# Eight cores, six gated layers: the queries' cosine product read from PSUM, with three engines' orders moved and matmuls added ahead

## The chip, the cores and the metric

The kernel runs on the 8 cores of one Trainium2 chip, two cores to each of four sequences. The cores don't talk to each other. The metric is the device time in microseconds of the slowest core. The median of three runs of the kernel before is 512.37 us (510.5 to 516.39).

## The reference, cut to what matters

```
xn = layernorm(x)                                   # x: 4 x 512 x 128
s  = attention(xn)                                  # 16 heads of 8, whole sequence ("layer 0")
y  = xn
for i in range(6):                                  # the stack
    t = shift_tokens(y)                             # upper 64 channels from the token before
    q, k, v = split(t @ Wqkv[i])                    # 16 heads of 64
    q, k = l2norm(q) * qs, l2norm(k) * ks
    q = q * cos * scale + rotate_half(q) * sin * scale
    k = k * cos / scale + rotate_half(k) * sin / scale
    y = local_attention(q, k, v) @ Wo[i] + y        # windows of 32, each sees itself and the one before
    y = (a * gelu(gate)) @ W2[i] + y                # a, gate from layernorm(shift_tokens(y)) @ W1[i]
out = x + s * silu(y)
```

## The kernel before, in words

A core owns 288 tokens of its sequence and works on up to 14 windows of 32 tokens, channels on the partitions. Nearly all of it is float32; layer 0 takes its scores from bf16 pieces. The program has two stages: layer 0 (to about 92 us in the profile), and the six layers of the stack.

**Layer 0** on TensorE is 36 tiles of scores (`l0_tile`; 512 columns each), whose row maxima VectorE reduces (L1201), and behind them 32 units of exponentials and their products with V (`l0_unit`, `l0_pv`). The first tile waits for a chain of DMAs (`a_st`, `a_qst`), after the stack's first queries, keys, values and norms have been done.

**The stack** is cut into 12 parts (two per layer: windows up to 8, windows from 8 on) and each part into two items (head pairs 0 to 3 and 4 to 7): 24 items. Every engine runs an order written out by hand (`ORDER`): one string for each of four slots in turn, slot i being the stretch in which item i is scored. A mark with a `+` is the step of the next slot's item, taken early. In slot i the engines also project item i+1 (queries Q, keys K, values V, norms N), put out item i-1 (O0, O1), and in even slots project and normalise the part just finished (Y, C, A; y, ce, L, d), in odd slots run its gated hidden layer (H0 to H2, D; g0 to g2; G0 to G2, z).

The steps that matter here:

- Q (`query`) writes the four 128-row queries into PSUM banks 0 and 1 (`bQ`). ScalarE copies them with a scale into SBUF (`project`, L747: `qE`) and then writes their squares (`squares`, L755). POOL multiplies `qE` by the sine (`sine`, L1249: uq, uk), VectorE multiplies it by the cosine (`cosine`, L974: cq, ck), shuffles POOL's result (`swap`, L983: hq, hk), and POOL adds the two (`join`, L1258: jq, jk).
- The values' matmuls (`value`: Va, Vb) reuse the queries' PSUM banks, so they wait until ScalarE has read the queries twice (`q_ev`, `sq_ok[0]`). The norms (Na, Nb) come behind them on TensorE; VectorE's step n has six instructions in four pieces (L990 transposes the norms' sums, L996; then L912, L915, L918; then L1002 writes `rk_row`), with ScalarE's two of `roots` in the middle. POOL's W (`outer`, L1268) makes from `rk_row` the weights that VectorE's w0 and w1 (L1013) multiply the scores by.
- T0 and T1 (`turned`, L1043) empty the output banks, which the next scores (S0, S1) overwrite.
- G0 (`gated`, L1098) empties the PSUM bank that H2 writes. z (L1110 to L1118) gives the layer's result, on which the next part's Q waits.

VectorE's order in the odd slots begins with G0, G1, T1, G2, w0, z; the last four pieces of n stand at the end of the even slot ahead of it. In every slot the pieces of one engine run strictly in the order written.

Of the kernel before, what the change touches and what calls it, by code (L numbers as in the profile page):

```python
# [16 lines left out]
W = 32  # L17
# [4 lines left out]
NPAR = 5 + 2 * HN  # L22
# [19 lines left out]
GP = PAIRS // 2  # L42
# [22 lines left out]
    ACT=("E1 Z v ce L r",  # L65
         "G g0 g1 g2 X E0 q sq k sk E1 v r k+ sk+ q+ sq+ E0+ E1+",
         "v ce L r",
         "G g0 g1 g2 X Z E0 q sq k sk E1 v r k+ sk+ q+ sq+ E0+"),
    DVE=("T1 w0 cq w1 y t0 t1 hq hk d d d d n n ck s s T0+ n n n n",
# [3 lines left out]
    POOL=("n0 n1 uq uk jq jk n0+ W",  # L73
          "uq uk jq n1 jk W n0+",
          "n1 uq uk jq jk W n0+",
# [11 lines left out]
def gated_stack_kernel(nc, x, wq0, wl0, wk0, wv0, vec0, wog0, qkv, wo, par, w1, w2,  # L87
# [5 lines left out]
    with ctx:  # L93
# [144 lines left out]
        def need(eng, s, n):  # L238

            if n > 0:  # L240
                eng.wait_ge(s, n)


        def place(i):
            part, g = i // 2, i % 2
            return part, g, i % 2, *windows(part)
# [128 lines left out]
        def _(pe):  # L375
# [25 lines left out]
            def halves(a, b, half):  # L401

                middle = (a + b + 1) // 2
                return range(middle, b) if half else range(a, middle)
# [21 lines left out]
            def value(i, half):  # L426
                part, g, _, ka, _, e = place(i)
                pe.wait_ge(q_ev, i + 1)
                pe.wait_ge(sq_ok[0], i + 1)
                for w in halves(ka, e, half):  # L430
                    for pp in range(2):
                        for hh in range(2):
                            r = 64 * pp + 32 * hh
                            o = mm(bQ[r:r + 32, 128 * (w - ka):128 * (w - ka) + 128].rearrange("p (k c) -> p k c", k=2),
                                   xa[:, W * w:W * w + W], slab[:, part // 2 % 2, GP * g + pp:GP * g + GP:2, 2, 64 * hh:64 * hh + 64])
                if half:
                    o.then_inc(v_mm, 1)

            def norms(i, t):
                part, g, _, ka, _, e = place(i)  # L440
                n = (e - ka) * W
                pe.wait_ge(k_ev, i + 1)
                for k in range(2):
                    pe.wait_ge(sq_ok[k], i + 1)
                for p in range(2):
                    for pp in range(2):
                        o = mm(bK[64 * pp:64 * pp + 64, 0:n], sums_to[2 * t + p], (sqq, sqk)[t][:, 2 * p + pp, 0:n],
                               start=t + p == 0, stop=t + p == 2)
                if t:
                    o.then_inc(ss_mm, 1)  # L450
# [214 lines left out]
            def l0_weigh(n):  # L665
                l0_unit(n)
                if n >= 4 and n % 4 >= 2:
                    l0_pv(n // 4 - 1, n % 4 - 2)
# [3 lines left out]
            pe.wait_ge(a_k3, 48)  # L672
            for t in range(2):
                norms(0, t)
            pe.wait_ge(a_st[0], 32)
            pe.wait_ge(a_qst[0], 48)
            pe.wait_ge(init_a, 5)
            for n in range(len(turns)):
                g, j = turns[n]
                if n == MT:  # L680
                    pe.wait_ge(a_st[1], 32)
                    pe.wait_ge(a_qst[1], 48)
                if j == MT:
                    l0_maxima(n)
                else:
                    l0_tile(n)
                    if g == 1 and j >= MT - EARLY:
                        l0_weigh(j - MT + EARLY)
                    elif g >= 2 and j:
                        l0_weigh(8 * (g - 2) + j - 1 + EARLY)  # L690
            for n in range(16 + EARLY, 32):
                l0_weigh(n)
            l0_pv(7, 0)
# [17 lines left out]
        def _(act):  # L711
# [29 lines left out]
            def project(i, t):  # L741
                part, _, _, ka, _, e = place(i)
                n, src = (e - ka) * W, (bQ, bK)[t].rearrange("p (k t) -> p k t", k=GP)
                act.wait_ge((q_mm, k_mm)[t], i + 1)
                need(act, cos_ok[t], i)
                need(act, u_ok[t], i)
                act.activation((qE, kE)[t][:, :, 0:n], src[:, :, 0:n], ACT.Identity,  # L747
                               scale=scale(part // 2, t)).then_inc((q_ev, k_ev)[t], 1)
# [125 lines left out]
        def _(v):  # L874
# [91 lines left out]


            def cosine(i, t):
                _, g, par, ka, _, e = place(i)
                n = (e - ka) * W  # L970
                v.wait_ge((q_ev, k_ev)[t], i + 1)
                need(v, s_mm, 2 * i - 2)
                dst = qr[par][:, :, 0:n] if t == 0 else kr[g][:, :, W * ka:W * e]
                v.tensor_tensor(dst, (qE, kE)[t][:, :, 0:n],  # L974
                                rot_sb[:, 2 * t:2 * t + 1, W * ka:W * e].broadcast_to([128, GP, n]), ALU.mult).then_inc(cos_ok[t], 1)

            SWAP = [(i + 16) % 32 for i in range(32)]

# [416 lines left out]
```

## Time and profile before

| | before |
|---|---|
| median of the runs | 512.37 us |
| the profiled execution: its time, the span of its slowest core (6) | 513.48 us, 511.3 us |
| spans of the eight cores | 498.0 to 511.3 us |
| busy: PE, DVE, ACT, POOL | 83%, 75%, 53%, 54% |
| chain that ended last: PE, DVE, issue, ACT, DMA | 40%, 37%, 11%, 7%, 4% |
| mean granted TensorE clock, core 6 and core 5 | 0.925 and 0.958 |

Times in the rows below are microseconds from the start of the core's span. In a row of the timeline the first number is the start, the second the length (with xN, of N instructions merged), and the bracket the engine's idle time ahead of it, with what ended it. Float32 matmuls are recorded twice each. POOL's lengths are rough.

### The profile page before, as it was taken

The numbers are of one execution on the slowest core, as the hardware profiler recorded it, in microseconds if no ns is written. First come the engines' busy times: TensorE is split into PE (matmuls) and PEld (weight loads), VectorE is DVE, ScalarE is ACT, GpSimd is POOL, SyncE is SP. The second block draws the span as 40 slices with busy tenths as digits, with TensorE's granted clock in tenths as the row PEclk, the third lists the DMA queues.
The fourth block names the chain that finished last, engine by engine and source line by source line (L and its number), as shares of the span: only waits on it lengthen the run. The fifth ranks groups of instructions, "written<-read, shape, count | busy, mean of one in ns | idle before, by whom it ended". The sixth has DMA issues, their size and how long they took to land.

```text
span 511.3 us, 20864 instructions; the slowest of 8 cores (498.0 to 511.3 us)
## 1 busy us (share of the span) xinstructions
PE 423.6 (83%) x8861; PEld 320.2 (63%) x8861; DVE 382.0 (75%) x870; ACT 272.5 (53%) x824; POOL 274.0 (54%) x183
## 2 busy tenths in 40 slices
PE   3845988968988979987988889889888888987895
PEld 1610324757766768766767677677666767776674
DVE  5659673586978965988958979779787897769843
ACT  3210456717666535666635675466645557565533
POOL 6442002457738736737729657377573955549510
PEclk9975599978999968999979999899999989999889
DMA  7753000110111101111111121011211112000000
GB/s 175 168 103 113 1 2 2 33 32 19 51 44 31 48 19 32 49 44 38 41 32 35 37 68 49 21 45 35 71 48 33 38 30 71 18 3 3 3 3 12
DMA packets 20267, 21.72 MB, mean 42 GB/s; under 512 B 2033, under 2 KB 18720, under 8 KB 20128
## 3 DMA queue, kind: packets, MB, share of 16 engines
q1 hardware_dynamic: 19960, 19.74, 14.3%
q8 instruction: 70, 1.15, 1.0%
q10 hardware_dynamic: 216, 0.66, 0.8%
q14 instruction: 21, 0.17, 0.1%
HBM read 18.67 MB, written 0.52 MB: 38 GB/s over the span
## 4 chain that ended last, share of the span: by engine, by line
PE 40%; DVE 37%; issue 11%; ACT 7%; DMA 4%; POOL 1%; SPq 0%; DVEq 0%; ACTq 0%
PE PS L377 39%; ACT temps L770 4%; DVE temps L983 3%; DVE root_t L915 3%; DVE root_t L912 3%; DVE kr L974 3%; DVE qr L974 2%; DVE mx L1201 2%; DVE temps L1023 2%; DVE temps L1013 2%; DVE oT L1043 2%; DVE rk_row L1002 2%; DMA kst<-oT 2%; DVE ss_t L990 2%; DMA kst<-kst 1%
## 5 line engine op out<-in xcount | busy, mean ns | idle before, releaser
L1249 POOL TENSOR_TENSOR temps<-temps,rot_sb 128x768 f32<-128x768 f32 (+5 forms) x48 | 100.0, 2104 | 79.6 <-ACT temps L747 79.6
L770 ACT ACTIVATE temps<-temps,low 128x64 f32<-128x64 f32 x256 | 85.6, 339 | 42.7 <-DVE low L1016 42.7
L377 PE MATMUL PS<-V,temps 32*32 32x64 f32 x4064 | 71.4, 217 | 12.8 <-DVE temps L1023 11.3
L377 PE MATMUL PS<-xa,slab 128*128 128x192 f32 (+5 forms) x384 | 77.2, 354 | 4.0 <-DVE xa L1050 1.8
L377 PEld LDWEIGHTS PS<-V,temps 32*32 32x32 f32 x4064 | 60.6, 106 | 29.3 <-DVE temps L1023 15.9
L747 ACT ACTIVATE temps<-PS,par_all 128x768 f32<-128x768 f32 (+5 forms) x48 | 42.0, 874 | 63.5 <-PE PS L377 47.5
L377 PEld LDWEIGHTS PS<-xa,slab 128*128 128x128 f32 x384 | 66.1, 206 | 9.3 <-DVE V L954 3.1
L1258 POOL TENSOR_TENSOR kr<-kr,temps 128x768 f32<-128x768 f32 (+5 forms) x24 | 41.8, 1743 | 35.9 <-DVE kr L974 29.2
L1258 POOL TENSOR_TENSOR qr<-qr,temps 128x768 f32<-128x768 f32 (+5 forms) x24 | 43.0, 1790 | 23.0 <-DVE temps L983 23.0
L1277 POOL TENSOR_TENSOR oT<-oT,rd_row 128x384 f32<-128x384 f32 (+4 forms) x48 | 46.5, 979 | 9.4 <-DVE rd_row L1035 9.2
L770 ACT ACTIVATION_READ_ACCUMULATOR temps<-temps,low 128x1 f32 x256 | 48.9, 191 | 0.0
L377 PE MATMUL PS<-xc,w_sb 128*128 128x192 f32 (+9 forms) x144 | 31.6, 345 | 20.5 <-DVE hid L1098 15.7
L1268 POOL TENSOR_TENSOR weights<-rk_row,rn 128x768 f32<-128x768 f32 (+4 forms) x24 | 32.0, 1333 | 27.9 <-DVE rk_row L1002 27.9
L983 DVE STREAM_SHUFFLE temps<-temps 128x768 f32<-128x768 f32 (+5 forms) x48 | 46.5, 993 | 0.0
L974 DVE TENSOR_TENSOR qr<-temps,rot_sb 128x768 f32<-128x768 f32 (+5 forms) x24 | 30.3, 1264 | 19.5 <-ACT temps L747 19.5
L377 PE MATMUL PS<-kr,qr 64*32 64x64 f32 (+1 forms) x2048 | 43.8, 236 | 0.8 <-POOL kr L1258 0.7
L377 PEld LDWEIGHTS PS<-kr,qr 64*32 64x32 f32 x2048 | 35.3, 119 | 9.7 <-issue 8.3
L377 PE MATMUL PS<-temps,const_sb 128*64 128x192 f32 (+5 forms) x384 | 38.3, 332 | 1.8 <-DMA kst<-oT 1.4
L755 ACT ACTIVATE temps<-PS 128x768 f32<-128x768 f32 (+5 forms) x48 | 37.4, 780 | 1.6 <-issue 1.6
L377 PE MATMUL PS<-slab,xa 128*32 128x128 f32 x1104 | 35.2, 274 | 2.5 <-ACT temps L755 2.5
L377 PEld LDWEIGHTS PS<-xc,w_sb 128*128 128x128 f32 (+1 forms) x144 | 21.4, 185 | 25.4 <-issue 22.1
L1013 DVE TENSOR_TENSOR temps<-PS,weights 128x384 f32<-128x384 f32 (+4 forms) x48 | 24.3, 506 | 16.1 <-PE PS L377 13.4
(124 smaller groups left out, 724.5 us busy)
## 6 DMA issues: line engine op xcount, KB each, us to landing
slab<-qkv SPq DMA_DIRECT2D x40, 192.0 KB, 2.3
wo_sb<-wo SPq DMA_DIRECT2D x10, 256.0 KB, 2.9
w_sb<-w SPq DMA_DIRECT2D x6, 341.0 KB
slab<-qkv SPq DMA_DIRECT2D x1, 1536.0 KB, 10.6
rot_sb<-rot SPq DMA_DIRECT2D x1, 896.0 KB, 12.3
w_sb<-w SPq DMA_DIRECT2D x6, 128.0 KB
kst<-kst SPq DMA_DIRECT2D x2, 288.0 KB
wo_sb<-wo SPq DMA_DIRECT2D x1, 512.0 KB, 5.1
```

The source lines that it names most:

```text
L377: return pe.matmul(o, l, r, start=start, stop=stop, **k)
L747: act.activation((qE, kE)[t][:, :, 0:n], src[:, :, 0:n], ACT.Identity, scale=scale(part // 2, t)).then_inc((q_ev, k_ev)[t], 1)
L755: act.activation((sqq, sqk)[t][:, :, 0:n], src[:, :, 0:n], ACT.Square).then_inc(sq_ok[t], 1)
L770: n = act.activation(seg, seg, ACT.Exp, bias=low[:, par, p, w:w + 1], scale=-1.0, accum_out=psums[:, par, p, w:w + 1])
L912: v.tensor_tensor(t, a, r, ALU.mult).then_inc(s, 1)
L974: v.tensor_tensor(dst, (qE, kE)[t][:, :, 0:n], rot_sb[:, 2 * t:2 * t + 1, W * ka:W * e].broadcast_to([128, GP, n]), ALU.mult).then_inc(cos ...
L983: v.stream_shuffle(a, a, SWAP).then_inc(sh_ok[t], 1)
L1013: v.tensor_tensor(mine, bank(4 + p)[:, 0:64 * nq].rearrange("p (w c) -> p w c", c=64), weights[:, p, 0:nq, :], ALU.mult).then_inc(x_ok, 1)
L1249: pool.tensor_tensor((uq, uk)[t][:, :, 0:n], (qE, kE)[t][:, :, 0:n], rot_sb[:, 2 * t + 1:2 * t + 2, W * ka:W * e].broadcast_to([128, GP, n ...
L1258: pool.tensor_tensor(r, r, (uq, uk)[t][:, :, 0:n], ALU.add).then_inc(r_ok[t], 1)
L1268: pool.tensor_tensor(weights[:, :, 0:nq, :], rows, rn[:, par, 0:2, qa - ka:e - ka].unsqueeze(3).broadcast_to([128, 2, nq, 2 * W]), ALU.mul ...
L1277: pool.tensor_tensor(a, a, rd_row[:, par, p, 0:nq].rearrange("p w c -> p (w c)").unsqueeze(1).broadcast_to([128, 2, W * nq]), ALU.mult).th ...
```

## The change: one product's source, three orders, and added matmuls

`cosine` for the queries no longer multiplies ScalarE's copy in SBUF. It is one `scalar_tensor_tensor` that reads the queries in PSUM, multiplies by the scale (a column of `par_all`) and by the cosine. It waits for `sq_ok[0]`, that is, for ScalarE's copy and squares of the same banks, where it waited for the copy alone (`q_ev`); the values' matmuls wait for it (`cos_ok[0]`), and ScalarE's next copy into `qE` does not any more. ScalarE's copy stays: POOL's sine product reads it. The keys' product is as before.

In the orders, ScalarE's ce stands ahead of v in the even slots; VectorE's G0 moves from the head of the odd slots to the end of the even slots, ahead of the last four pieces of n; and T0 moves ahead of the same four pieces at the end of the odd slots. On TensorE six matmuls of 256 columns, whose result nobody reads, are put behind the first norms, and one of 128 columns behind each tile of layer 0 that has no unit behind it in the first two groups (15 of them).

```diff
-    ACT=("E1 Z v ce L r",
+    ACT=("E1 Z ce v L r",
          "G g0 g1 g2 X E0 q sq k sk E1 v r k+ sk+ q+ sq+ E0+ E1+",
-         "v ce L r",
+         "ce v L r",
          "G g0 g1 g2 X Z E0 q sq k sk E1 v r k+ sk+ q+ sq+ E0+"),
-    DVE=("T1 w0 cq w1 y t0 t1 hq hk d d d d n n ck s s T0+ n n n n",
-         "G0 G1 T1 G2 w0 z w1 cq t0 u hq n n hk ck t1 n n n n T0+ s s",
-         "T1 w0 cq w1 y t0 t1 hq hk d d d d n n ck s s T0+ n n n n",
-         "G0 G1 T1 G2 w0 z w1 cq t0 hq n n hk ck t1 n n n n T0+ s s"),
+    DVE=("T1 w0 cq w1 y t0 t1 hq hk d d d d n n ck s s T0+ G0+ n n n n",
+         "G1 T1 G2 w0 z w1 cq t0 u hq n n hk ck t1 T0+ n n n n s s",
+         "T1 w0 cq w1 y t0 t1 hq hk d d d d n n ck s s T0+ G0+ n n n n",
+         "G1 T1 G2 w0 z w1 cq t0 hq n n hk ck t1 T0+ n n n n s s"),
...
                 pe.wait_ge(q_ev, i + 1)
                 pe.wait_ge(sq_ok[0], i + 1)
+                pe.wait_ge(cos_ok[0], i + 1)
...
             for t in range(2):
                 norms(0, t)
+            for _ in range(6):
+                mm(bank(3)[:, 0:256], centre, const_sb[:, 0:256])
             pe.wait_ge(a_st[0], 32)
...
                     elif g >= 2 and j:
                         l0_weigh(8 * (g - 2) + j - 1 + EARLY)
+                    elif g < 2:
+                        mm(bank(3)[:, 0:128], centre, ident)
...
                 act.wait_ge((q_mm, k_mm)[t], i + 1)
-                need(act, cos_ok[t], i)
+                if t:
+                    need(act, cos_ok[t], i)
                 need(act, u_ok[t], i)
...
             def cosine(i, t):
-                _, g, par, ka, _, e = place(i)
+                part, g, par, ka, _, e = place(i)
                 n = (e - ka) * W
-                v.wait_ge((q_ev, k_ev)[t], i + 1)
+                v.wait_ge((sq_ok[0], k_ev)[t], i + 1)
                 need(v, s_mm, 2 * i - 2)
-                dst = qr[par][:, :, 0:n] if t == 0 else kr[g][:, :, W * ka:W * e]
-                v.tensor_tensor(dst, (qE, kE)[t][:, :, 0:n],
-                                rot_sb[:, 2 * t:2 * t + 1, W * ka:W * e].broadcast_to([128, GP, n]), ALU.mult).then_inc(cos_ok[t], 1)
+                turn_by = rot_sb[:, 2 * t:2 * t + 1, W * ka:W * e].broadcast_to([128, GP, n])
+                if t == 0:
+                    scale = par_all[:, NPAR * (part // 2):NPAR * (part // 2) + 1]
+                    v.scalar_tensor_tensor(qr[par][:, :, 0:n], bQ.rearrange("p (k t) -> p k t", k=GP)[:, :, 0:n], scale, turn_by,
+                                           ALU.mult, ALU.mult).then_inc(cos_ok[t], 1)
+                else:
+                    v.tensor_tensor(kr[g][:, :, W * ka:W * e], kE[:, :, 0:n], turn_by, ALU.mult).then_inc(cos_ok[t], 1)
```

## Rows read from the trace of the kernel before

**Rows 1.** Spans of the cores: span, mean granted TensorE clock.
```profile
core 0: 508.0 us, clock 0.933
...
core 6: 511.3 us, clock 0.925
```

**Rows 2.** Slot 13 to slot 14 (start of w0) on cores 0, 1: engines' busy times, PEclk.
```profile
317.10:338.30 21.20, 20.00 (x325) 17.46 (x325) 12.35 (x29) 11.15 (x28) 10.22 (x7) 0.76 0.10 30
...
315.10:332.30 17.20, 15.29 (x325) 13.19 (x325) 12.87 (x30) 11.06 (x28) 10.91 (x7) 1.00 0.13 37
```

**Rows 3.** Timeline, start of odd slot 7: gelu, G0 and G1, W, H2, z.
```profile
220.04 0.81 ACT L820 ACTIVATE hid<-PS,hbias 128x192 f32<-128x192 f32 x2
...
222.04 0.70 DVE L1098 SCALAR_TENSOR_TENSOR hid<-PS,hbias,hid 128x192 f32<-128x192 f32 x2
...
222.20 1.48 POOL L1268 TENSOR_TENSOR weights<-rk_row,rn 128x768 f32<-128x768 f32 x1 [1.23 <-DVE rk_row L1002]
...
222.56 0.85 PE L377 MATMUL PS<-xc,w_sb 128*85 128x192 f32 x4 [1.37 <-DVE hid L1098]
...
225.73 0.42 DVE L1110 SCALAR_TENSOR_TENSOR xa<-PS,par_all,xT 64x192 f32<-64x192 f32 x1
```

**Rows 4.** Timeline, end of odd slot 7: sq, cq, sines, Va and Vb, n, jq.
```profile
229.47 0.80 ACT L755 ACTIVATE temps<-PS 128x768 f32<-128x768 f32 x1
...
229.60 0.96 DVE L974 TENSOR_TENSOR qr<-temps,rot_sb 128x768 f32<-128x768 f32 x1 [1.15 <-ACT temps L747]
...
229.65 4.38 POOL L1249 TENSOR_TENSOR temps<-temps,rot_sb 128x768 f32<-128x768 f32 x2 [5.02 <-ACT temps L747]
...
230.42 1.65 PE L377 MATMUL PS<-slab,xa 128*32 128x128 f32 x48 [0.48 <-ACT temps L755]
...
233.57 0.38 DVE L990 STREAM_TRANSPOSE ss_t<-PS 128x192 f32<-128x192 f32 x1 [0.23 <-PE PS L377]
...
233.99 1.85 DVE L996 TENSOR_SCALAR root_a<-ss_t 128x24 f32<-128x24 f32 x1
...
233.99 1.80 POOL L1258 TENSOR_TENSOR qr<-qr,temps 128x768 f32<-128x768 f32 x1
```

**Rows 5.** VectorE's groups by shape: count, busy us, mean ns; all read PSUM.
```profile
L1013 DVE TENSOR_TENSOR temps<-PS,weights 128x384 f32<-128x384 f32 x28 | 15.5, 553 | 8.0 <-PE PS L377 6.7 <-POOL weights L1268 1.2
...
L1075 DVE SCALAR_TENSOR_TENSOR xc<-PS,par_all,rstd 128x192 f32<-128x192 f32 x7 | 2.9, 410 | 0.0
...
L1013 DVE TENSOR_TENSOR temps<-PS,weights 128x192 f32<-128x192 f32 x8 | 2.8, 347 | 1.2 <-PE PS L377 1.1
```

**Rows 6.** Timeline: cosines in slots 0, 17 (keys) and 18, POOL's sines.
```profile
94.08 2.42 DVE L974 TENSOR_TENSOR qr<-temps,rot_sb 128x1024 f32<-128x1024 f32 x1
...
400.31 1.62 DVE L974 TENSOR_TENSOR kr<-temps,rot_sb 128x768 f32<-128x768 f32 x1
...
407.81 2.52 DVE L974 TENSOR_TENSOR qr<-temps,rot_sb 128x768 f32<-128x768 f32 x1
...
407.70 4.30 POOL L1249 TENSOR_TENSOR temps<-temps,rot_sb 128x768 f32<-128x768 f32 x2
```

**Rows 7.** Timeline, TensorE: the first matmul of S0 in slot 8.
```profile
241.91 0.30 PE L377 MATMUL PS<-mask_sb,ident 32*128 32x320 bf16 x1 [0.59 <-DVE oT L1043]
```

**Rows 8.** Layer 0: TensorE's timeline, and two stretches (busy times, PEclk).
```profile
34.33 2.60 PE L377 MATMUL PS<-kst,slab 96*128 96x512 bf16 x5 [4.74 <-DMA kst<-kst]
...
16.48 6.44 PE L377 MATMUL PS<-xa,slab 128*128 128x256 f32 x16 [1.59 <-DVE V L954]
...
58.80 1.19 PE L377 MATMUL PS<-temps 128*32 128x288 f32 x8
...
64.30 0.69 PE L377 MATMUL PS<-temps 128*32 128x288 f32 x8
...
34.00:50.00 16.00, 9.56 (x22) 1.79 (x22) 14.65 (x33) 0.46 (x2) 4.03 (x2) 0.50 0.33 94
50.00:62.00 12.00, 10.55 (x46) 3.52 (x46) 7.08 (x17) 5.21 (x8) 0.00 (x0) 0.50 0.00 1
```

## Prediction

> **What bounds the kernel now.** I read the spans of the cores first: they differ by up to 13 us for the same work, and the slow ones have the lower clock [rows 1]. Two cores side by side in the same slot say why: core 1 passes slot 13 to 14 in 17.20 us with the clock at 1.00, core 0 in 21.20 at 0.76 [rows 2]. So part of the time is TensorE's clock. Then the chain that ended last, which is TensorE and VectorE in turn, and the timelines of single slots, to see who waits for whom. In an odd slot VectorE is never ahead for long: it waits for the second gelu, for z's matmuls, for ScalarE's copy of the queries, for POOL's sine, and for the norms. In an even slot it waits for almost nothing, and TensorE waits for it.
>
> A second thing sits in the rows: VectorE and POOL hold each other up. In slot 7 a step on 24 columns took 1.85 us, and ended when POOL's join, begun at the same moment, ended after 1.80 [rows 4]. The queries' cosine, 0.96 us when it starts first [rows 4], took 2.52 when POOL's sine had begun 0.11 us before it [rows 6]. Reads from PSUM of the same kind show means that grow evenly with the columns [rows 5], so I take them as free of this.
>
> **The cosine.** Its new length isn't in the trace. VectorE's product from PSUM takes 347 ns on 192 columns and 553 on 384, which is 1.07 ns a column; the three-operand form with a scale took 410 where the two-operand one took 347 [rows 5]. On 768 columns: 553 + 384 x 1.07 + 63 = 1.03 us. The bounds are 0.96 (the free product from SBUF) and 2.52 (if POOL still held it up as in slot 18 [rows 6]). I take 1.03, the nearest rows.
>
> In the odd slots (eleven project queries) cq starts today when the copy ends, 229.60, and will wait for the squares, which end at 230.27 [rows 4]: 0.67 us later, behind VectorE's wait of 1.15. Va follows the squares today by 0.15 us (230.42); it will follow cq: 230.27 + 0.03 + 1.03 + 0.15 = 231.5, **1.06 us later**. Nothing on TensorE covers that, as Va, the norms and VectorE's n run on end to end (n starts at 233.57 after waiting for them [rows 4]). Behind n on VectorE stand hk, ck, t1 and the whole tail. That is 11 x 1.06 = 11.7 us of loss, if nothing gives it back.
>
> Two things do. POOL's sines start with cq today and took 4.38 for two [rows 4]; without the cosine in their way I expect 2 x 1.8, the length of POOL's join of the same size. So jq starts about 0.75 earlier. n then comes 1.06 later, jq 0.75 earlier, and the 1.85 us step, all but 0.2 of it a wait for jq, nearly meets jq's end. For slot 7 I count n's second piece ending at 235.2 or earlier where it ended at 235.84, even before the next item.
>
> **G0 and T0.** Today G0 and G1 start at 222.04, behind the last pieces of n; the first gelu of the pair that starts at 220.04 and takes 0.81 is over by about 220.45 [rows 3]. G0 ahead of n frees H2's bank 1.6 us earlier; TensorE itself is free 1.37 us before H2's 222.56. n is pushed back by G0's 0.35 and a short wait for the gelu, but its first piece is held up by POOL's join there anyway, so that its end, and W behind it, move by some 0.1 (an estimate; the whole 0.45 is the other bound). W today ends at 223.68; w0 and its minimum (0.55 each, [rows 5]) then end at 224.9, and z starts at 225.0 instead of 225.73: **0.7 us earlier**, since W and VectorE's own work now bound it. What was a wait for H2 becomes a wait for W.
>
> T0 ahead of n at the odd slots' end: S0 waits 0.59 us for it in slot 8 [rows 7] and no longer will; n's end hardly moves, being held by POOL's join there too. In the slots of that kind (4, 8, 12, 16, 20) S0, S1, Y and y run without a gap on TensorE, so it carries over; I take 0.45. ce ahead of v: TensorE's norms stand in front of A and mostly cover it; 0, at most 0.3 a slot either way.
>
> **The sum by kinds of slots, at full clock.**
> - 3, 7, 11, 15, 19: slot 7 gives 0.7 - 1.06 + 1.6 = 1.25 us earlier; two of the five haven't the long wait in n; I take 0.8 each: -4.0.
> - 5, 9, 13, 17, 21: there POOL holds ck up (1.62 in slot 17 [rows 6], 0.96 free), by about 0.65: 0.7 + 0.65 - 1.06 is 0.3, from which I take T0's push: 0.1 each: -0.5. Slot 23 has G0 alone: -0.7.
> - 18 and 22: cq 2.52 to 1.03, which the exponentials and the next transposition wait for: -3.0. Slot 0: 2.42 on 1024 columns to 1.30 [rows 6]: -1.1.
> - T0: -2.2; the cosine in the other even slots, where y waits for TensorE anyway: -0.6.
>
> Together -12.1 us.
>
> **Layer 0's matmuls.** The first tile comes after 4.74 us without a matmul, and from there to 62 us the clock is 0.50 [rows 8]. Eight matmuls at 58.80 took 1.19, the same at 64.30 0.69. Six added ones cost at most 6 x 0.80 = 4.8 us, at the length of the first queries' matmuls of the same size (6.44 for eight [rows 8]), and lie in the wait of 4.74: nothing, or 0.1. The 15 small ones stand while VectorE's reductions fill 14.65 of 16 us. If the clock stays up, 10.55 us of matmuls between 50 and 62 shrink by 0.42, that is 4.4, of which the DMAs of the maxima give some back. I take -3.5, between 0 and -5. Against it: the row from 34 to 50 shows TensorE busy for 9.56 of 16 us at clock 0.50, and the clock did not rise. The Trainium skill (TensorE: Matmul & The Clock Gate, Part 1) says that the low clock is the default and that activity releases it; by that the small matmuls would have to be activity enough, and if they are not, the term is -0.5.
>
> **The clock in the stack.** In the odd slots TensorE's longest idle stretch, the 1.37 us before H2 [rows 3], nearly goes; a new one of about 1.5 comes before Va (0.48 today [rows 4]), with dense work on both sides. Core 6 is 3.3 us behind core 0 with the lower clock [rows 1]. I take -4, between +4 (one fall more) and -10.
>
> Sum: -12.1 - 3.5 - 4 = -19.6 on the profiled 513.48, 493.9. That execution lies 1.1 above the median of the runs, so **493 us**.
>
> **Rivals.**
> - *The clock falls at the new wait.* Place: TensorE idle before Va. Price: a slot with a fall is 4.0 us longer [rows 2]. Without the clock's own gain the rest makes 496.8; with four such slots on the slowest core it is no change, from six or seven on slower: 496.8 + 6 x 4 = 521. For it: idle TensorE is where the clock fell before. Against it: the longest idle stretch only moves, and busy rows stand on both sides. The Trainium skill (TensorE: Matmul & The Clock Gate, HAM oscillation) says that waits between bursts of matmuls throttle the engine again, which is this case.
> - *POOL doesn't give the 1.06 back.* Then ten odd slots lose 0.36 each instead of gaining 4.5 in all: 8.1 worse, 501; with layer 0 giving 0.5 alone and no clock gain 508, no change.
> - *All falls of the stack go.* The clock gives 10: 486 or less, with layer 0's -5 484.
> - *The cosine from PSUM is held up by POOL like the other.* Then slots 0, 18 and 22 give nothing: 497, inside the forecast's own range.
>
> **How the numbers follow.** The forecast (486 to 501) has 0.57; below 486 0.12; POOL not giving back, 501 to 507, 0.15; no change 0.09; the clock rival 0.07. About 1%, 5 us, is what a measurement of this kernel can tell from no change. So faster by more: 0.84, within: 0.09, slower: 0.07. The range, 483 to 508, leaves out the clock rival, half of no change and the far end of the gains.
>
> **What would show it.** Right: in the trace after, the queries' cosine near 1.03 us in every slot, two sines near 3.6 on 768 columns, n's L996 without its 1.85 us, H2 without its 1.37 of waiting for VectorE, Va about 1.1 us behind the squares, 1.00 as the clock between 50 and 62 us. Wrong: slots with the clock at 0.50 behind Va; n or ck still waiting for POOL's joins at the new times; w0 waiting for W by more than I counted.

## The result, and the profile after

The kernel after takes **488.55 us** in the median of four runs (487.48 to 489.8), the kernel before beside it 511.44: a ratio of 0.953 [0.945, 0.961]. The forecast was 493 us, between 483 and 508. The profiled execution took 488.58 us where that of before took 513.48. In some runs the cores of one die show a lower clock than the others; all times and ratios below leave these runs out, and of E2, E5 and E10, whose profiles are such runs, what the other cores show is read.

The kernel's lines are 5 to 10 higher after: the cosine of the queries is L982, that of the keys L985, n begins at L1000 and L1006, w0 is L1023, G is L1108, POOL's sine L1259, join L1268 and W L1278. First the cores (span, mean granted clock), which answer [rows 1]:

```profile
core 2: 480.4 us, clock 0.975
...
core 5: 486.8 us, clock 0.961
```

Slot 13 to 14 on core 5 (columns as in [rows 2]):

```profile
312.25:328.81 16.56, 15.20 (x352) 12.93 (x354) 11.53 (x30) 10.28 (x27) 9.46 (x7) 1.00 0.14 39
```

It takes 16.56 at a clock of 1.00, where before one core took 17.20 at 1.00 and another 21.20 at 0.76. So two things changed: the slot itself is shorter, and the falls of the clock are gone. To keep the two apart I use one number more, the **floor**. For each stretch (to the first w0 of slot 0, from each slot's first w0 to the next one's, and the tail) the shortest of the eight cores is taken, and these are summed: in the stack, what a core would need that meets no fall and no other delay. (In layer 0 and slot 0 every core has the low clock at some time, so there the floor still holds some of it.) The span of the slowest core less the floor is what falls and delays cost.

| | before | after | change | predicted |
|---|---|---|---|---|
| floor, layer 0 | 89.0 | 89.2 | +0.1 | -3.5 |
| floor, the stack | 403.9 | 388.6 | -15.3 | -12.1 |
| slowest core above the floor | 18.3 | 9.0 | -9.3 | -4 |
| span of the slowest core | 511.3 | 486.8 | -24.5 | -19.6 |

(The parts of a column are rounded one by one.) The total was 5 us off because one term missed and two others were too small; that the errors have opposite signs (+3.6 in layer 0, -3.2 in the stack, -5.3 for the clock) brought it nearer than its parts, and that is luck. Now the rows that the prediction asked for. The start of slot 7 on core 5 (timeline):

```profile
213.25 0.81 ACT L826 ACTIVATE hid<-PS,hbias 128x192 f32<-128x192 f32 x2
213.70 0.42 DVE L1108 SCALAR_TENSOR_TENSOR hid<-PS,hbias,hid 128x192 f32<-128x192 f32 x1
...
215.41 1.47 POOL L1278 TENSOR_TENSOR weights<-rk_row,rn 128x768 f32<-128x768 f32 x1 [1.23 <-DVE rk_row L1012]
...
216.99 0.56 DVE L1023 TENSOR_TENSOR temps<-PS,weights 128x384 f32<-128x384 f32 x1 [0.57 <-POOL weights L1278]
```

G0 runs 0.45 us after the start of the gelus. The wait of 1.37 before H2 is gone, and w0 now waits 0.57 for W, as the prediction said it would. The same slot's end:

```profile
221.91 0.80 ACT L761 ACTIVATE temps<-PS 128x768 f32<-128x768 f32 x1
222.09 3.62 POOL L1259 TENSOR_TENSOR temps<-temps,rot_sb 128x768 f32<-128x768 f32 x2 [4.25 <-ACT temps L753]
...
222.75 1.02 DVE L982 SCALAR_TENSOR_TENSOR qr<-PS,par_all,rot_sb 128x768 f32<-128x768 f32 x1 [1.85 <-ACT temps L761]
...
223.91 1.52 PE L377 MATMUL PS<-slab,xa 128*32 128x128 f32 x48 [1.53 <-DVE qr L982]
...
225.65 1.83 POOL L1268 TENSOR_TENSOR qr<-qr,temps 128x768 f32<-128x768 f32 x1
...
226.93 0.38 DVE L1000 STREAM_TRANSPOSE ss_t<-PS 128x192 f32<-128x192 f32 x1 [1.67 <-PE PS L377]
227.34 0.18 DVE L1006 TENSOR_SCALAR root_a<-ss_t 128x24 f32<-128x24 f32 x1
```

Against [rows 4]: Va starts 1.20 behind the end of the squares (it was 0.15), the two sines take 3.62 instead of 4.38, jq starts 3.74 behind the start of the squares instead of 4.52, and the step of 1.85 takes 0.18. New is that VectorE waits 1.67 for the norms. By shape, over the whole kernel (count, busy us, mean ns, idle before):

```profile
L982 DVE SCALAR_TENSOR_TENSOR qr<-PS,par_all,rot_sb 128x768 f32<-128x768 f32 x14 | 14.2, 1013 | 18.3 <-ACT temps L761 18.3
L985 DVE TENSOR_TENSOR kr<-temps,rot_sb 128x768 f32<-128x768 f32 x14 | 13.3, 952 | 0.0
...
L1006 DVE TENSOR_SCALAR root_a<-ss_t 128x24 f32<-128x24 f32 x14 | 2.9, 204 | 0.5
```

The cosine from PSUM takes 1.01 us where 1.03 was forecast, in slot 18 too (it was 2.52 there, [rows 6]). Where TensorE waited, in the groups of before and of after (count, busy, mean ns, idle before and for whom), the matmuls of the hidden layer (H from xc, D from hid) and of the values:

```profile
L377 PE MATMUL PS<-xc,w_sb 128*128 128x192 f32 (+9 forms) x144 | 31.6, 345 | 20.5 <-DVE hid L1098 15.7 <-DVE xc L1081 4.5
...
L377 PE MATMUL PS<-hid,w_sb 128*128 128x192 f32 (+9 forms) x72 | 16.9, 381 | 1.5 <-DVE hid L1098 1.5
```
```profile
L377 PE MATMUL PS<-xc,w_sb 128*128 128x192 f32 (+9 forms) x144 | 29.6, 329 | 9.3 <-DVE xc L1091 7.0 <-DVE hid L1108 1.8
...
L377 PE MATMUL PS<-slab,xa 128*32 128x128 f32 x1104 | 36.8, 283 | 16.7 <-DVE qr L982 16.7
...
L377 PE MATMUL PS<-hid,w_sb 128*128 128x192 f32 (+9 forms) x72 | 13.6, 325 | 7.5 <-DVE hid L1108 7.4
```

H2's wait for G0, 15.7 us, went to 1.8; a wait of 16.7 for the cosine came, at another place. But part of the old wait only moved on: D now waits 7.4 us for the gated tiles, where it waited 1.5, as G1 and G2 still stand behind n. It waits longest ahead of slot 5, 1.53 us on every core; on core 5 (timeline):

```profile
181.46 1.22 PE L377 MATMUL PS<-hid,w_sb 128*128 128x192 f32 x6 [1.53 <-DVE hid L1108]
```

Last, layer 0 (core 5; first the timeline, then the stretches of [rows 8]):

```profile
21.35 1.12 ACT L753 ACTIVATE temps<-PS,par_all 128x1024 f32<-128x1024 f32 x1 [8.80 <-PE PS L377]
21.43 2.82 ACTq L841 DMA_DIRECT2D slab<-scr_q  x6
...
24.30 1.02 ACT L761 ACTIVATE temps<-PS 128x1024 f32<-128x1024 f32 x1 [1.83 <-issue]
...
25.47 1.28 DVE L982 SCALAR_TENSOR_TENSOR qr<-PS,par_all,rot_sb 128x1024 f32<-128x1024 f32 x1 [5.53 <-ACT temps L761]
...
26.90 3.64 PE L377 MATMUL PS<-slab,xa 128*32 128x128 f32 x64 [2.13 <-DVE qr L982]
...
30.47 3.07 PE L377 MATMUL PS<-temps,const_sb 128*64 128x256 f32 x16
...
33.47 2.86 PE L377 MATMUL PS<-const_sb 128*128 128x256 f32 x12
...
36.16 0.38 PE L377 MATMUL PS<-kst,slab 96*128 96x512 bf16 x1
```
```profile
34.00:50.00 16.00, 11.66 (x59) 8.62 (x57) 13.24 (x31) 0.46 (x2) 4.03 (x2) 0.89 0.32 91
50.00:62.00 12.00, 10.59 (x42) 4.02 (x42) 7.80 (x19) 4.56 (x7) 0.00 (x0) 0.50 0.01 2
```

Here the change has its loss, as this core shows it. The first cosine waits for the squares, and on ScalarE these stand behind six DMA issues of 2.82 us. TensorE waits 2.13, its clock falls at 25.96, Va and the norms run at half speed, and the added matmuls now end where the first tile starts instead of lying in a wait.

### The profile page after: what moved, and what is told of

Read it like the earlier page. It is cut to its first block, busy times and chain, and to the rows that moved or that the text cites. A ratio compares the mean times of both kernels' runs of the same rounds, so it can differ in the third digit from the quotient of the medians.

```text
span 486.8 us, 20948 instructions; the slowest of 8 cores (480.4 to 486.8 us)
## 1 busy us (share of the span) xinstructions
PE 415.1 (85%) x8903; PEld 319.2 (66%) x8903; DVE 352.3 (72%) x870; ACT 272.0 (56%) x824; POOL 254.0 (52%) x183
## 4 chain that ended last, share of the span: by engine, by line
PE 38%; DVE 26%; issue 14%; ACT 11%; POOL 7%; DMA 1%; ACTq 1%; SPq 0%; DVEq 0%; POOLq 0%
PE PS L377 38%; ACT temps L776 7%; POOL weights L1278 4%; DVE temps L993 3%; DVE qr L982 2%; POOL kr L1268 2%; DVE mx L1211 2%; ACT temps L761 2%; DVE root_t L918 2%; DVE temps L1033 2%; DVE temps L1023 2%; DVE kr L985 1%; DVE low L1026 1%; POOL qr L1268 1%; DVE ss_t L1000 1%
## 5 line engine op out<-in xcount | busy, mean ns | idle before, releaser
L1259 POOL TENSOR_TENSOR temps<-temps,rot_sb 128x768 f32<-128x768 f32 (+5 forms) x48 | 83.3, 1754 | 65.3 <-ACT temps L753 65.3
L377 PE MATMUL PS<-xa,slab 128*128 128x192 f32 (+5 forms) x384 | 75.3, 348 | 6.2 <-DVE xa L1060 3.1
L377 PEld LDWEIGHTS PS<-xa,slab 128*128 128x128 f32 x384 | 64.5, 202 | 12.0 <-issue 8.6
L1268 POOL TENSOR_TENSOR kr<-kr,temps 128x768 f32<-128x768 f32 (+5 forms) x24 | 41.8, 1743 | 43.1 <-DVE kr L985 35.9
L1268 POOL TENSOR_TENSOR qr<-qr,temps 128x768 f32<-128x768 f32 (+5 forms) x24 | 42.9, 1788 | 26.9 <-DVE temps L993 26.8
L377 PE MATMUL PS<-slab,xa 128*32 128x128 f32 x1104 | 36.8, 283 | 16.7 <-DVE qr L982 16.7
L1278 POOL TENSOR_TENSOR weights<-rk_row,rn 128x768 f32<-128x768 f32 (+4 forms) x24 | 31.9, 1331 | 30.6 <-DVE rk_row L1012 30.6
L1287 POOL TENSOR_TENSOR oT<-oT,rd_row 128x384 f32<-128x384 f32 (+4 forms) x48 | 43.1, 908 | 5.8 <-DVE rd_row L1045 5.5
L982 DVE SCALAR_TENSOR_TENSOR qr<-PS,par_all,rot_sb 128x768 f32<-128x768 f32 (+5 forms) x24 | 23.5, 980 | 29.8 <-ACT temps L761 29.8
L377 PEld LDWEIGHTS PS<-slab,xa 128*32 128x32 f32 x1104 | 30.5, 113 | 20.8 <-issue 20.5
L377 PE MATMUL PS<-kr,qr 64*32 64x64 f32 (+1 forms) x2048 | 40.2, 225 | 0.7 <-POOL kr L1268 0.7
L377 PEld LDWEIGHTS PS<-kr,qr 64*32 64x32 f32 x2048 | 32.3, 111 | 8.6 <-issue 6.8
L1023 DVE TENSOR_TENSOR temps<-PS,weights 128x384 f32<-128x384 f32 (+4 forms) x48 | 24.4, 509 | 18.3 <-POOL weights L1278 10.5
L377 PE MATMUL PS<-xc,w_sb 128*128 128x192 f32 (+9 forms) x144 | 29.6, 329 | 9.3 <-DVE xc L1091 7.0
## 6 DMA issues: line engine op xcount, KB each, us to landing
slab<-qkv SPq DMA_DIRECT2D x1, 1536.0 KB, 11.6
```

Source lines behind the costliest of these rows:

```text
L377: return pe.matmul(o, l, r, start=start, stop=stop, **k)
L982: v.scalar_tensor_tensor(qr[par][:, :, 0:n], bQ.rearrange("p (k t) -> p k t", k=GP)[:, :, 0:n], scale, turn_by, ALU.mult, ALU.mult).then_i ...
L1023: v.tensor_tensor(mine, bank(4 + p)[:, 0:64 * nq].rearrange("p (w c) -> p w c", c=64), weights[:, p, 0:nq, :], ALU.mult).then_inc(x_ok, 1)
L1259: pool.tensor_tensor((uq, uk)[t][:, :, 0:n], (qE, kE)[t][:, :, 0:n], rot_sb[:, 2 * t + 1:2 * t + 2, W * ka:W * e].broadcast_to([128, GP, n ...
L1268: pool.tensor_tensor(r, r, (uq, uk)[t][:, :, 0:n], ALU.add).then_inc(r_ok[t], 1)
L1278: pool.tensor_tensor(weights[:, :, 0:nq, :], rows, rn[:, par, 0:2, qa - ka:e - ka].unsqueeze(3).broadcast_to([128, 2, nq, 2 * W]), ALU.mul ...
```

## The experiments

For every run: its times; span of the profiled execution (in brackets for E2, E5 and E10, see above); floor and the stack's part of it; TensorE's mean wait, over all cores, before Va in the eleven odd slots and before H0 to H2 (the longest in each slot); and the falls of the clock from 1.00 to 0.50 in the stack, counted over all cores by place: at the turn from an even to an odd slot (4.5 us before the odd slot's first w0 to 1 us behind it), in the middle of slots 18 and 22, elsewhere. Falls in slot 0, of which every core of every kernel has at least one, and those at the very end of the program are left out.

| | times | span | floor (stack) | Va | H | falls |
|---|---|---|---|---|---|---|
| before | 513.48 (profiled) | 511.3 | 493.0 (403.9) | 0.22 | 1.36 | 23, 6, 0 |
| after | 487.5 to 489.8 | 486.8 | 477.8 (388.6) | 1.20 | 0.43 | 0, 0, 4 |
| E1 no cosine | 492.2, 493.8 | 492.0 | 484.2 (395.4) | 0.23 | 0.47 | 0, 4, 6 |
| E2 cosine only | none | (512.2) | 488.3 (398.2) | 1.13 | 1.39 | 21, 0, 1 |
| E3 no added matmuls | 484.1 to 489.1 | 483.8 | 477.0 (387.9) | 1.19 | 0.44 | 0, 0, 2 |
| E4 waits only | 509.5 | 507.7 | 497.5 (407.0) | 2.14 | 0.46 | 0, 0, 29 |
| E5 squares first | 486.1 | (493.6) | 475.9 (388.4) | 1.19 | 0.40 | 0, 0, 1 |
| E6 shuffles first | 487.1 to 488.2 | 486.4 | 476.4 (386.8) | 1.19 | 0.43 | 0, 0, 5 |
| E7 G0 back | 504.9, 507.7 | 503.2 | 487.5 (397.7) | 1.10 | 1.53 | 30, 0, 1 |
| E8 = E5 + E6 | 485.5, 487.2 | 485.4 | 476.4 (386.6) | 1.23 | 0.43 | 0, 0, 2 |
| E9 = E8 - matmuls | 481.7, 483.4 | 480.9 | 474.2 (385.8) | 1.21 | 0.44 | 0, 0, 2 |
| E10 T0, ce back | 495.0 | (498.2) | 481.1 (391.7) | 1.19 | 0.25 | 0, 0, 7 |
| E11 after again | 488.2 to 490.3 | 486.5 | 478.4 (388.7) | 1.23 | 0.44 | 0, 0, 2 |

The kernel after has its four falls all in slot 5, on cores 0, 3, 5 and 7, 1.1 to 1.4 us behind the first w0: just outside the turn as it is counted here, and 1.5 to 1.8 us behind the end of D's wait of 1.53. These cores take 19.7 us for that slot and the others 16.9 to 17.1, and they are the four with the longest spans. So the turn is not wholly free of falls after the change. That D's wait is their cause is likely but not shown: the four other cores have the same wait and no fall.

**E1: the orders and the matmuls without the cosine.** The cosine is as before, with its wait for the copy and without Va's wait.

```diff
-                v.wait_ge((sq_ok[0], k_ev)[t], i + 1)
+                v.wait_ge((q_ev, k_ev)[t], i + 1)
...
-                if t == 0:
-                    ...
-                    v.scalar_tensor_tensor(qr[par][:, :, 0:n], bQ..., scale, turn_by, ALU.mult, ALU.mult)
-                else:
-                    v.tensor_tensor(kr[g][:, :, W * ka:W * e], kE[:, :, 0:n], turn_by, ALU.mult)
+                v.tensor_tensor(dst, (qE, kE)[t][:, :, 0:n], rot_sb[...], ALU.mult)
```

> The changed kernel without its cosine edit: the queries' product reads ScalarE's copy again, with the old waits; the new orders and the added matmuls stay. Theory P (the read from PSUM pays for its own wait by taking VectorE and POOL apart): the pairs of sines go back from 3.6 to 4.4 us, the products of slots 0, 18 and 22 to about 2.4, and the time is 6 to 10 us above the changed kernel's 488.5, near 496; the first tile of layer 0 comes about 2 us earlier than with the edit, which is in this sum. Rival O (the orders carry the gain, the edit's 1.06 us of waiting in eleven slots is a loss): 476 to 487, faster than the changed kernel.

Ratio 0.964 [0.952, 0.976]; the profiled execution took 493.78. Its cosine, by shape:

```profile
L978 DVE TENSOR_TENSOR qr<-temps,rot_sb 128x768 f32<-128x768 f32 x14 | 18.9, 1348 | 11.1 <-ACT temps L751 11.1
```

The mean is 1.35 us against 1.01. The cosine is worth 6.8 us of the stack's floor: 4.1 in slots 0, 18 and 22, 1.6 in the eleven odd slots from 1 to 21, the rest elsewhere. In the time it is some 5 us: theory P holds, at less than its 6 to 10. With it go the four falls in slots 18 and 22.

**E2: the cosine without the orders and the matmuls.** All strings of `ORDER` are as before; of them the two that count most:

```diff
-    DVE=("... ck s s T0+ G0+ n n n n",
-         "G1 T1 G2 w0 z w1 cq t0 u hq n n hk ck t1 T0+ n n n n s s",
+    DVE=("... ck s s T0+ n n n n",
+         "G0 G1 T1 G2 w0 z w1 cq t0 u hq n n hk ck t1 n n n n T0+ s s",
...
-            for _ in range(6):
-                mm(bank(3)[:, 0:256], centre, const_sb[:, 0:256])
...
-                    elif g < 2:
-                        mm(bank(3)[:, 0:128], centre, ident)
```

> The kernel before with the cosine edit alone; orders as before, no added matmuls. Theory P: 5 to 8 us below the 511.4 of before, 503 to 507, with H2 still waiting 1.2 to 2.2 us for G0 and the clock still falling in some odd slots. Rival O: 515 to 522, slower than before, since Va is 1.06 us later in eleven slots. Rival C (the calm clock of the stack comes from the edit, not from G0's place): near 497, with no falls in the stack.

There is no time that can be compared, so there is no ratio. The floor is 4.7 us under that of before, the stack's 5.7, near theory P's 5 to 8; TensorE's wait before H is still 1.39, and 21 falls are left at the turn, but none in the middle of slots 18 and 22. What calms the clock at the turn is in the orders, which is against rival C.

**E3: the kernel after without the 21 added matmuls.**

```diff
-            for _ in range(6):
-                mm(bank(3)[:, 0:256], centre, const_sb[:, 0:256])
...
-                    elif g < 2:
-                        mm(bank(3)[:, 0:128], centre, ident)
```

> The changed kernel without the added matmuls of layer 0. Theory L (they shorten layer 0 by 1 to 2 us from its first tile on, as the two traces show, and the late first tile comes from the cosine's wait for the first squares): 1 to 2 us above the changed kernel, 490, with the first tile near 34 us and the clock at 0.50 up to about 60 us. Rival F (the six matmuls ahead of the first tile are what makes it late): 486 to 488, with the first tile near 32 us.

Ratio 0.952 [0.943, 0.961], the same as with them. In the median of the cores the first tile comes at 32.4 us instead of 34.5, and in the mean of the cores the low clock between 20 us and slot 0 lasts 27 us instead of 18. The matmuls do hold the clock for longer, and cost about what that gives: rival F holds for the first tile, and theory L's gain of 1 to 2 us doesn't show.

**E4: the orders, the matmuls and the new waits, with the product still read from SBUF.** This is E1 with the kernel after's two waits (ScalarE's next copy still waits for the product, as in E1); against E1:

```diff
+                pe.wait_ge(cos_ok[0], i + 1)
...
-                v.wait_ge((q_ev, k_ev)[t], i + 1)
+                v.wait_ge((sq_ok[0], k_ev)[t], i + 1)
```

> The changed kernel with all its waits (the product waits for the squares, the values' matmuls wait for the product), but the product itself reads ScalarE's copy in SBUF, as before. Theory P: all of the cost and none of the pay: 8 to 12 us above the kernel without the edit, near 505, as n's second piece and the products still stand behind POOL. Rival W (the wait costs nothing, since VectorE waits in these slots anyway): the same as the kernel without the edit, within 2 us.

The profiled execution took 509.51, and the stack's floor is 11.6 us above E1's, 11.3 of it in the eleven odd slots. TensorE's first row of waits (us in total, times, longest), then, in the timeline, slot 7's sines, cosine and Va:

```profile
PE PS L377 <- DVE qr L979: 33.6, 15, 4.3
```
```profile
227.64 4.31 POOL L1254 TENSOR_TENSOR temps<-temps,rot_sb 128x768 f32<-128x768 f32 x2 [4.25 <-ACT temps L752]
228.29 1.96 DVE L979 TENSOR_TENSOR qr<-temps,rot_sb 128x768 f32<-128x768 f32 x1 [1.86 <-ACT temps L760]
...
230.40 1.52 PE L377 MATMUL PS<-slab,xa 128*32 128x128 f32 x48 [2.48 <-DVE qr L979]
```

The later cosine starts behind the sine's start and takes 1.96 here, 1.84 in the mean of its fourteen of this size. Theory P holds: reading PSUM is what makes the wait bearable. And here the prediction's first rival is seen at work: 29 falls, all in odd slots and 6.9 to 9.6 us behind their first w0, which is where Va waits (slot 7's Va comes 7.9 behind it).

**E5: layer 0's first squares ahead of the DMA issues.**

```diff
             project(0, 0)
+            squares(0, 0)
             act.wait_ge(a_scrq, 32)
...
-            squares(0, 0)
             project(0, 1)
```

> The kernel after the change, with one edit: ScalarE's squares of the first item in layer 0 stand ahead of the six DMA issues that follow its copy. Theory D: layer 0 gained nothing because the first cosine, which now waits for these squares, waits in fact for the six issues (2.8 us); then the first cosine starts about 2.8 us earlier, the first tile of layer 0 comes at about 32.5 us in the median of the cores (34.5 after the change, 32.1 before it), and the time falls by 1.5 to 2 us, to about 487. The rival: the loads that those issues start are needed so early that moving them back costs as much; then the first tile stays within 0.5 us of 34.5, or what follows it waits for the loads, and the time is unchanged.

On core 0:

```profile
22.33 1.02 ACT L761 ACTIVATE temps<-PS 128x1024 f32<-128x1024 f32 x1
...
23.49 1.28 DVE L982 SCALAR_TENSOR_TENSOR qr<-PS,par_all,rot_sb 128x1024 f32<-128x1024 f32 x1 [3.78 <-ACT temps L761]
...
24.92 1.95 PE L377 MATMUL PS<-slab,xa 128*32 128x128 f32 x64 [0.34 <-DVE qr L982]
...
26.80 1.95 PE L377 MATMUL PS<-temps,const_sb 128*64 128x256 f32 x16
```

TensorE's wait falls from 2.13 to 0.34, and the values and norms run at the full clock (1.95 and 1.95 for 3.64 and 3.07). The first tile comes at 32.0 in the median, 2.5 us earlier; the floor falls by 1.9. Theory D holds at that place; the first cosine itself came only 1.5 earlier. The floor's gain is not shown to last: to slot 0's first w0 the floor is 87.5 here and 89.2 in the kernel after, but 89.8 in E8, which has the same layer 0. The one time, 486.05, says no more than that the time isn't longer.

**E6: the keys' shuffles ahead of n in the odd slots.**

```diff
-"... cq t0 u hq n n hk ck t1 T0+ n n n n s s"
+"... cq t0 u hq hk n n ck t1 T0+ n n n n s s"
```

> The kernel after the change, with one edit: in the odd slots VectorE's shuffles of the keys (hk) stand ahead of the first two pieces of n instead of behind them. Theory N: since the values' matmuls wait for the cosine, n waits 1.4 to 1.9 us on TensorE's norms in each odd slot with nothing else to do, and this is now on the path; then the shuffles (about 0.7 us) fit into that wait, everything behind n on VectorE comes 0.7 us earlier in eleven slots, and the time falls by 5 to 8 us, to 481 to 484. The rival: what bounds the odd slots behind n is POOL (its join of the queries, then the keys' sines and W); then VectorE's steps move but W and w0 do not, and the floor of the odd slots changes by less than 0.2 us each, 2 us in all.

Ratio 0.953 [0.943, 0.963], no gain that the time shows. Slot 1 on core 0:

```profile
121.12 1.83 POOL L1268 TENSOR_TENSOR qr<-qr,temps 128x768 f32<-128x768 f32 x1
...
122.40 0.38 DVE L1000 STREAM_TRANSPOSE ss_t<-PS 128x192 f32<-128x192 f32 x1
...
122.92 1.94 DVE L985 TENSOR_TENSOR kr<-temps,rot_sb 128x768 f32<-128x768 f32 x1
```

n starts no sooner, as the norms bound it, but the shuffles fill its wait, and the keys' cosine behind it starts 0.9 us earlier in this slot, now beside POOL's join: 1.94, and 1.24 in the mean of 14, for 0.95. The eleven odd slots gain 3.1 us of the floor, mostly less the more the cosine is held up (slot 1, at 1.94, nothing; 17 and 21, at 1.40, 0.47 each; 3, where it stays free, 0.98), and the even slots give 1.2 back. Theory N's wait was real, its price was not: it had counted on VectorE's steps keeping their lengths.

**E7: G0 back at the head of the odd slots**, everything else as after.

```diff
-    DVE=("... ck s s T0+ G0+ n n n n",
-         "G1 T1 G2 w0 z ...",
+    DVE=("... ck s s T0+ n n n n",
+         "G0 G1 T1 G2 w0 z ...",
```

> The kernel after the change, with G0 back at the head of the odd slots, as before the change; the cosine, T0's place, ce's place and the added matmuls stay. Theory G: G0's early place removed TensorE's wait for H2 of 1.2 to 2.6 us, and with it the falls of the clock in the stack; then that wait is back, the low-clock time in the stack goes from about 10 us to over 25 in the mean of the cores, the stack's floor rises by 4 to 8 us, and the time is 495 to 502. The rival: it is T0 and ce that calm the clock and shorten the even slots; then the low-clock time stays near 10 us, the floor rises by under 3, and the time stays below 492.

The ratio is 0.989 [0.974, 1.003]: without this one mark of an order string the change can't be told from nothing by the time. Core 3, the start of slot 13 (timeline), and the stretches from slot 13's first w0 to slot 14's on core 7 and on core 3:

```profile
316.29 0.73 ACT L826 ACTIVATE hid<-PS,hbias 128x192 f32<-128x192 f32 x2
...
318.28 0.70 DVE L1108 SCALAR_TENSOR_TENSOR hid<-PS,hbias,hid 128x192 f32<-128x192 f32 x2
...
318.80 0.37 PE L377 MATMUL PS<-xc,w_sb 128*85 128x192 f32 x1 [1.78 <-DVE hid L1108]
```
```profile
316.26:333.43 17.17, 15.67 (x353) 13.43 (x357) 11.53 (x30) 11.10 (x28) 9.46 (x7) 1.00 0.13 38
...
320.62:341.84 21.22, 20.20 (x353) 17.61 (x357) 12.23 (x30) 11.09 (x28) 9.49 (x7) 0.77 0.10 31
```

TensorE waits 1.78 for H2's bank, the clock of this core falls at 320.18, and the slot costs 21.22 instead of 17.17, as in [rows 2]. G0's place is worth 9.1 us of the stack's floor and 30 falls; the span goes from 503.2 to 486.8 with it. Theory G holds, and even its upper end, 502, was too low.

**E8: E5 and E6 together**, both diffs above.

> Both edits at once: layer 0's first squares ahead of the six DMA issues, and the shuffles of the keys ahead of n in the odd slots. Theories D and N: the gains stand at different places and add up, some 480 (478 to 483). The rival, that POOL bounds the odd slots and the loads bound layer 0: 487 to 489, as after the change.

485.5 and 487.2 us, ratio 0.950 [0.936, 0.963]; floor 476.4. The gains don't add up: E6's alone is the same, and the 478 to 483 of theories D and N isn't reached.

**E9: E8 without the added matmuls**, so the diffs of E3, E5 and E6.

> The kernel after the change without the 21 added matmuls, with layer 0's first squares ahead of the DMA issues and the shuffles of the keys ahead of n. Theory: each of the three took 0 to 2 us off the floor by itself (0.8, 1.9 and 1.4), so that the floor comes to some 474 to 476 and the time of the undisturbed runs to 483 to 485, 3 to 5 us under the kernel after. The rival: the first tile of layer 0 then waits for its loads and the rest is not additive; the time is that of the kernel after, 487 to 489.

**This beats both kernels**: 481.7 and 483.4 us, ratio 0.938 [0.928, 0.947], where the kernel after on the same chip (E11) has 488.2 to 490.3. Its two ends in the list of cores:

```profile
core 1: 476.4 us, clock 0.964
...
core 3: 480.9 us, clock 0.950
```

The floor is 4.2 us under E11's, 2.9 of it in the stack. The low clock lasts longer in layer 0 than in the kernel after, which says again that the matmuls were not worth their time.

**E10: T0 and ce back**, everything else as after.

```diff
-    ACT=("E1 Z ce v L r",
+    ACT=("E1 Z v ce L r",
...
-         "G1 T1 G2 w0 z w1 cq t0 u hq n n hk ck t1 T0+ n n n n s s",
+         "G1 T1 G2 w0 z w1 cq t0 u hq n n hk ck t1 n n n n T0+ s s",
```

> The kernel after the change, with T0 behind the last four pieces of n in the odd slots and ce behind v in the even slots, as before the change; G0's early place, the cosine and the added matmuls stay. The prediction's theory: T0 is worth 0.45 us in each of slots 4, 8, 12, 16 and 20, so the floor rises by 2.2 us and the time is about 491. The rival, from the run with G0 back: T0 and ce together are worth 0.5 us at most, and the time stays within 1 us of the kernel after on the same chip.

The stack's floor is 3.0 above that of E11; the one time, 495.0, is longer than the 491 expected. So they count, by the floor near the forecast (2.2), though most of it shows in slots 3, 7, 11, 15 and 19 (1.8), less in the slots behind them (0.8), where the prediction put it. E2 and E7 differ by them and the matmuls, and by no more than 0.5 in the stack's floor: with G0 late they are worth little or nothing.

**E11: the kernel after once more.**

> The kernel after the change once more, unchanged, on the same chip as the two others, so that differences of 1 to 3 us are not read across chips. Expected: 487 to 490, the floor 477 to 478, and the low-clock time in the stack about 10 us in the mean of the cores.

It repeats: span 486.5, floor 478.4, no fall at the turn as counted; one core falls in slot 5 again.

## Why the prediction was right, and where it was not

- **The cosine's length: right.** 1.01 for 1.03, and free of POOL in every slot; slots 0, 18 and 22 give 4.1 by E1's floor, as summed.
- **Its place in the odd slots: the losses right, the refund too small.** Va comes 1.05 later behind the squares for the 1.06 forecast. E4 prices the waits at 11.3 us in the eleven slots, near the 11.7 of the sum, but partly by chance, since its cosine is also held up (1.84 in the mean). The step that failed is the term of -0.5 for slots 5, 9, 13, 17 and 21, which counted the wait as a loss and ck's 0.65 as nearly all of the refund; less G0's 0.7 a slot, the prediction has the cosine cost these and the five others 2.5 us together. By E1 it gains 1.6 in the eleven. From the squares' end to ck's end most odd slots take 6.58 now for 6.35 (shortest cores): 0.8 of the 1.06 is paid back by then, and the rest behind ck, for which I have no single row.
- **G0: mechanism right, size nearly.** H2's wait went, W became the bound, as written. 0.7 in eleven slots makes 7.7; E7 has 9.1. Not in the prediction: 5.9 us of wait moved on to D, and slot 5's is long enough to go with falls on four cores.
- **The clock in the stack: right in sign, less than half in size.** The term was -4, and the slowest core came 9.3 us nearer the floor. I had read the falls off two cores of one slot, and H2's wait off slot 7, 1.37, where it is 2.6 ahead of slot 5, at whose turn five cores fall. Counted over all cores, 23 of the 29 falls of before lie at the turn, where TensorE waits for H2, and six in slots 18 and 22, at the time of the held-up cosine. The change takes away both and, with them, all 29 falls (E7 and E1 bring back those of the turn and four of the six); four others came, behind D's wait ahead of slot 5. "All falls go" had a chance of 0.12; the rows for more stood in the trace of before. (That rival's times are misadded: -12.1 - 3.5 - 10 makes 486.8 and with layer 0's -5 485.3, for the 486 and 484 written.)
- **Layer 0's matmuls: missed.** Forecast -3.5; the floor is 0.1 longer. Two steps failed. The six matmuls were costed as lying in the wait of 4.74, but the change itself fills that wait: item 0's cosine waits for its squares like any other, and in layer 0 six DMA issues stand between copy and squares. I costed the wait in the stack and not there. And 50 to 62 us on core 5 still has a clock of 0.50. (The "eight matmuls" at 58.80 are four, recorded twice each; the sum uses only the ratio of the clocks.) The clock did hold longer (18 us low instead of 26, mean of the cores), but it gave back less than was spent. The row that I had set against it, TensorE busy for 9.56 of 16 us at 0.50, was the better witness. Setting the first step right doesn't bring the -3.5: E5 and E8 have the first tile back at 32.0 and 32.7, and layer 0's floor is 87.5 and 89.8 there, for 89.0 before.
- **The rival "the clock falls at the new wait"** did not come true, but E4 shows that it was no idle fear: with a mean wait of 2.14 before Va there are 29 falls, with 1.20 none at that place. The Trainium skill (TensorE: Matmul & The Clock Gate, HAM oscillation) has waits between bursts of matmuls throttle the engine; E4 and E7 agree, and the fall in E7's slot 13 cost 4.05 us. Its example is longer waits, for DMAs, so "which is this case" said too much: here they are waits for VectorE, of 2.14 us in the mean in E4 and 1.53 in E7.

## What to carry to other kernels

Where TensorE's clock varies between cores, count the falls of all cores by their place in the loop before costing anything: here most lay at two waits, and one mark moved in an order string took 23 of 29 away. Then look where the wait went: here part of it came up again one matmul group later. When a step that waits is moved behind another, cost it in every stage that runs it; the first item of a pipeline often runs in another order of the queue. Matmuls added to hold the clock have to be costed against the kernel as it is after the rest of the change, not before.

## What the hardware showed unexpectedly

- VectorE's product with one operand in PSUM never met POOL: 14 times 1.01 us in the kernel after, while POOL's sines ran beside it. With both in SBUF it took 0.96 free and up to 2.5 beside a sine, and POOL's sines themselves fell from 2.20 to 1.82 in the mean once it was gone. The Trainium skill (GPSIMD Engine Reference, Specifications) says that GpSimd shares its SBUF interfaces with VectorE, with contention for instructions of two SBUF inputs; these rows agree. That the new instruction has three operands is not the reason: the same form with its tiles in SBUF (L915) takes 0.18 us free and is held up to the end of a POOL step, in the trace of before:

```profile
275.41 1.81 POOL L1258 TENSOR_TENSOR kr<-kr,temps 128x768 f32<-128x768 f32 x1
...
275.52 1.74 DVE L915 SCALAR_TENSOR_TENSOR root_t<-root_t,rn 128x24 f32<-128x24 f32 x1
```
- The hold-up can move rather than vanish: in E6 the keys' cosine, started earlier, slid under a POOL step (0.95 to 1.24 in the mean).
- The same wait can be harmless at one place: after the change TensorE waits 16.7 us for the cosine, more than the 15.7 that it had waited for G0 before, and there is no fall where it does, though it waits up to 1.84 at a time there; of the waits of 1.53 for D ahead of slot 5, four of eight went with a fall.
